# One stage of a graph network kernel: batch norm and layer norm of 100,000 rows moved from the transposed form on TensorE to the row form on VectorE and GpSimd

## The chip, the core and the metric

The kernel runs on one core of a Trainium2 chip. The metric is the device time of one execution in microseconds. Engines go by the profile's names: PE is TensorE (PEld its weight loads), DVE is VectorE, ACT is ScalarE, POOL is GpSimd, SP is SyncE, which here only issues DMAs.

## The reference, cut to what matters

A graph of N = 100,000 nodes with 96 channels and 50,000 edges goes through four residual layers, each closed by a layer norm. The change touches the end of the third:

```python
def _L2_gnn_ref(...):
    ...
    h = fused @ fus_w + fus_b
    mean = jnp.mean(h, axis=0)
    var = jnp.mean((h - mean) ** 2, axis=0)
    h = (h - mean) * jax.lax.rsqrt(var + BN_EPS) * bn_gamma + bn_beta
    return jax.nn.relu(h)
...
x = _layernorm(x + _L1_gnn_ref(...), axis=-1)
x = _layernorm(x + _L2_gnn_ref(...), axis=-1)
x = _layernorm(x + _L3_gnn_ref(...), axis=-1)
```

In the kernel `h` lies in a DRAM table `mid` when the stage begins, and the column sums for mean and variance are known. What is left is x3 = layernorm(x2 + relu(mid * a + b)), where a and b are one number per channel.

## The kernel before, in words

The kernel is a row of stages (`Phase`), each with its own buffers, its own semaphores and a barrier of all engines at its end. Nothing of one stage runs beside the next. Within a stage each engine has its own instruction stream, written in program order; semaphores tie the streams together. `Resident` holds what lives through all stages.

`batch_norm` (L2426) turns the column sums into the two numbers per channel: `coefficients`, 128 partitions x 2 x 96, the same row on every partition, and `affine`, 96 partitions x 2, one channel on each partition. It also makes `centring`, a 96 x 96 matrix (the identity minus 1/96).

The stage `cheb_norm` (built by `slot_rows`, L1818) runs two jobs together. A job works through batches of 8 x 128 rows of 96 channels: a tile is 128 partitions x 8 rows x 96 = 768 columns.

- the dense job, tag `x3` (named `cheb_norm_x_...` in the rows, since the profile drops digits), 98 batches, one for every 1024 nodes. It is a `ChannelNormRows` (L1669).
- the slots' job, tag `ends`, 49 batches, rows gathered per edge slot. It is a `NormRows` (L1623).

Each job has steps q = -2, -1, 0, ..., two per batch. `share` deals the 202 steps of the dense job over the 104 steps of the slots' job, so that each engine's stream holds one step of `ends`, then one or two of `x3`, and so on. Nothing but this dealing and the semaphores sets the order.

`Rows.vector_norm` and `scalar_norm` are the layer norm that all such jobs share. DVE at an even q centres batch q/2 - 1 (L1019 the sum of each row, L1021 the subtraction of the mean) and inverts the root of batch q/2 - 2 (L1036); at an odd q it sums the squares of batch q//2 - 1 (L1027, `vary`). ACT squares (L1060), takes the root (L1066), and, where `scaled_by_act` is set, multiplies each of the 8 rows by its inverse (L1053); otherwise DVE does (L1040). The DVE stream of a job waits for ACT's square ahead of L1027.

`ChannelNormRows` overrides the start of it. PE transposes a half tile of `mid` (L1135, four 128 x 96 blocks, so that a channel is a partition), ACT reads it from PSUM and computes relu(mid * a + b) in one instruction (L1688, the scale and the bias are one number per partition), PE multiplies by `centring` (L1143), which brings the rows back to row form with their mean taken away, and DVE adds x2 from SBUF to the product in PSUM (L1705). x2 comes out of the layer norm before and has mean zero, so nothing is left to centre, and `centre` is empty.

`NormRows` works in row form on DVE alone: mid * a (L1652), + b (L1654), relu and + x2 in one scalar_tensor_tensor (L1658), then centring and the rest as above.

SP issues the loads of batch i + 2 and then the store of batch i - 3 in the step of batch i (L905, L932); tiles are four deep (`DEPTH`). POOL issues nothing in this stage.

The stage after it, `gine1` (an `edge_pass` with a `GineRows` job, names `gine_...` and `gine_conv_...`), reads what the dense job stored.

Of the kernel before, what the change touches and what calls it, by code (L numbers as in the profile page):

```python
# [5 lines left out]
P = 128  # L6
C = 96
# [22 lines left out]
class Order:  # L30


    def __init__(self, eng, sem):
        self.eng, self.sem, self.count, self.per = eng, sem, 0, None
# [237 lines left out]
class MapScatter:  # L272
# [8 lines left out]
    def buffers(self, ph):  # L281
        self.entry = ph.sbuf("entry", [P, self.k.T, 2])
# [569 lines left out]
class Rows:  # L852
# [216 lines left out]
    def vector_setup(self, ph, dve): pass  # L1069
# [553 lines left out]
class NormRows(Rows):  # L1623
# [6 lines left out]
    def __init__(self, nc, k, tag, dense, batches, x, mid, out):  # L1630
        super().__init__(nc, k, tag, dense, batches, [("x", x), ("mid", mid)], out)

    def buffers(self, ph):
        self.row_buffers(ph)
        self.mid = self.tiles["mid"][:, :, :, 0:C]

# [5 lines left out]

    def vector_setup(self, ph, dve):
        self.norm_setup(ph, dve)

    def vector(self, ph, dve, q):
        nc, i = self.nc, q // 2
        if q % 2 == 0 and 0 <= i < self.count:
            m = i % self.DEPTH
            mid, rows = self.mid[:, m, :, :], self.rows[:, m, :, :]  # L1650
            self.landed(ph, dve, i)
            nc.vector.tensor_tensor(mid, mid, self.wide(0), ALU.mult).then_inc(self.sem(ph, "scaled"), 1)  # L1652
            dve.wait_ge(self.sem(ph, "scaled"), i + 1)
            nc.vector.tensor_tensor(mid, mid, self.wide(1), ALU.add).then_inc(self.sem(ph, "moved"), 1)  # L1654
            if i >= self.DEPTH:
                self.left(ph, dve, i - self.DEPTH)
            dve.wait_ge(self.sem(ph, "moved"), i + 1)
            nc.vector.scalar_tensor_tensor(rows, mid, 0.0, self.tiles["x"][:, m, :, 0:C], ALU.max, ALU.add)\  # L1658
              .then_inc(self.sem(ph, "filled"), 1)
        self.vector_norm(ph, dve, q)  # L1660
# [6 lines left out]


class ChannelNormRows(Linear):  # L1669

    normed, after_turn = True, "product"

    def __init__(self, nc, k, tag, dense, batches, x, mid, out, scaled_by_act):
        self.scaled_by_act = scaled_by_act
        super().__init__(nc, k, tag, dense, batches, mid, out, skip=x)

    def buffers(self, ph):
        self.linear_buffers(ph)  # L1680

    def copy(self, ph, eng, q, act):
        if not 0 <= q < 2 * self.count:
            return
        eng.wait_ge(self.sem(ph, "turned"), q + 1)
        if q >= 2:
            eng.wait_ge(self.sem(ph, self.after_turn), q - 1)
        self.nc.scalar.activation(self.turned_rows[0:C, q % 2, :, :], self.turned[q % self.banks][:, :, :], ACT.Relu,  # L1688
                                  bias=self.k.affine[:, 1:2], scale=self.k.affine[:, 0:1])\
            .then_inc(self.sem(ph, "copied"), 1)  # L1690

    def centre(self, ph, dve, i): pass

    def vector_setup(self, ph, dve):
        self.norm_setup(ph, dve)

    def vector(self, ph, dve, q):
        i, m = q // 2, q // 2 % self.DEPTH
        if 0 <= q < 2 * self.count:
            if q % 2 == 0 and i >= self.DEPTH:  # L1700
                self.left(ph, dve, i - self.DEPTH)
            g0 = q % 2 * 4
            self.landed(ph, dve, i)
            dve.wait_ge(self.sem(ph, "product"), q + 1)
            self.nc.vector.tensor_tensor(self.rows[:, m, g0:g0 + 4, :], self.product[q % self.banks][:, :, :],  # L1705
                                         self.tiles["skip"][:, m, g0:g0 + 4, 0:C], ALU.add)\
                .then_inc(self.sem(ph, "taken"), 1)
            if q % 2:
                dve.wait_ge(self.sem(ph, "taken"), q + 1)
                dve.sem_inc(self.sem(ph, "centred"), 1)  # L1710
        self.vector_norm(ph, dve, q)

    def scalar_setup(self, ph, act):
        act.wait_ge(self.sem(ph, "spare"), 1)

    def scalar(self, ph, act, q):
        self.copy(ph, act, q + 2, True)
        self.scalar_norm(ph, act, q)

    def tensor(self, ph, pe, q):  # L1720
        self.turn(ph, pe, q + 2)
        if 0 <= q < 2 * self.count:
            pe.wait_ge(self.sem(ph, "copied"), q + 1)
            self.multiply(ph, pe, q, self.turned_rows[0:C, :, :, :], self.k.centring[:, :])
# [701 lines left out]
def batch_norm(nc, k, gamma, beta):  # L2426

    with Phase(nc, "batch", ["loaded", "own", "rooted", "varied", "ready", "wide"]) as ph:
# [16 lines left out]
        def _(dve):  # L2445
# [28 lines left out]
            own.step(nc.vector.tensor_copy(k.affine[:, 0:1], square))  # L2474
            own.step(nc.vector.tensor_copy(k.affine[:, 1:2], shift))
            own.step(nc.vector.tensor_scalar(k.centring[:, :], k.ident[0:C, 0:C], -1.0 / C, None, ALU.add))
# [14 lines left out]
class Resident:  # L2491


    def __init__(self, nc, stack, N, E):
# [37 lines left out]
        self.affine = sb("affine", [C, 2])  # L2532
        self.centring = sb("centring", [C, C])


def graph_layers(nc, out, x, src, dst, edge_weight, W, b, slope, w2, b2, w3, b3, w4, b4, attn_w, attn_b,
                 fus_w, fus_b, gamma, beta, W_l0, b_l0, W_l1, b_l1, W00, b00, W01, b01, W10, b10, W11, b11):
    with ExitStack() as stack:
# [81 lines left out]
        slot_rows(nc, k, "cheb_norm", ChannelNormRows(nc, k, "x3", True, (0, batches), x2, mid, x3, True),  # L2620
# [36 lines left out]
```

## Time and profile before

| | us |
|---|---|
| three runs, median (lowest, highest) | 14903.54 (14902.41, 14905.88) |
| the profiled execution, its time | 14902.41 |
| its span | 14900.7 |
| busy PE / DVE / ACT / POOL | 5032.5 / 8526.5 / 3799.2 / 8529.7 |
| granted clock of PE, mean | 0.614 of full speed |

The span runs from the first to the last instruction of one execution; the time of the execution is 1.7 us more. Busy time is a sum over a row of stages with different limits, so no engine is busy all the time and none is the limit of the whole. The granted clock has two levels, 0.5 (1.2 GHz) and 1.0 (2.4 GHz); a number between them is a mean over both. The stage `cheb_norm` takes about 678 us of the span, from 12070.8 to 12748.8.

### The profile page before, as it was taken

What the parts mean: (1) busy time and instruction counts of PE and PEld (TensorE: products, weight loads), DVE (VectorE), ACT (ScalarE), POOL (GpSimd) and SP (SyncE); (2) the same over time, 40 slices, a digit from 0 to 9 for tenths busy, and PEclk for the clock granted to TensorE, in tenths of its full rate; (3) what the DMA queues carried; (4) which work ended last, traced back from release to release, by engine and by line L of the source; (5) the groups of instructions that cost most, each with busy time, mean ns of one, the idle gap of its engine ahead of it and who ended that gap; (6) DMA issues with size and microseconds to landing.
All of it is one profiled execution on the core that took longest, in us unless ns stands there. A gap on an engine that the chain in (4) does not pass through costs nothing. (4 is left out here: it accounts for less than half of the span.)

```text
span 14900.7 us, 104766 instructions
## 1 busy us (share of the span) xinstructions
PE 5032.5 (34%) x25061; PEld 4094.7 (27%) x25061; DVE 8526.5 (57%) x13835; ACT 3799.2 (25%) x9597; POOL 8529.7 (57%) x8672
## 2 busy tenths in 40 slices
PE   0000012000000002100015335576409976888876
PEld 0000002000000001100014334455308866666544
DVE  8860345444444445422577679776644468558765
ACT  0000011000000001100442342466402357654431
POOL 0567777777777777777227630477673410540767
PEclk9855555555555555555555555677659976899555
DMA  6200234433433344311565433344324457777753
GB/s 212 110 5 1 60 96 133 117 111 111 118 111 110 111 119 123 108 54 54 176 210 160 116 102 127 112 136 129 109 78 131 134 200 272 245 243 246 219 166 107
DMA packets 953813, 1967.82 MB, mean 132 GB/s; under 512 B 322912, under 2 KB 330957, under 8 KB 949616
## 3 DMA queue, kind: packets, MB, share of 16 engines
q1 hardware_dynamic: 674928, 1585.65, 31.2%
q0 software_dynamic: 278272, 375.46, 11.2%
q8 instruction: 207, 3.39, 0.1%
q14 instruction: 406, 3.33, 0.1%
HBM read 1192.75 MB, written 783.59 MB: 133 GB/s over the span
## 5 line engine op out<-in xcount | busy, mean ns | idle before, releaser
L724 POOL DMA_INDIRECT hop_odd_raw<-hop_table,i_hop x1176 | 1112.3, 946 | 393.6 <-issue 371.3
L724 POOL DMA_INDIRECT hop_even_raw<-hop_table,i_hop x1176 | 1112.3, 946 | 387.9 <-issue 348.5
L520 POOL DMA_INDIRECT gine_raw<-x,dst_other x392 | 380.4, 970 | 815.1 <-POOLq L89 695.9
L520 POOL DMA_INDIRECT cheb_raw<-x,i_near x392 | 445.7, 1137 | 654.3 <-POOLq L89 535.1
L520 POOL DMA_INDIRECT gine_raw<-conv,i_near x392 | 396.4, 1011 | 611.7 <-POOLq L89 492.4
L1773 POOL DMA_INDIRECT own_raw<-x,i_dst x392 | 388.0, 990 | 602.9 <-POOLq L89 483.7
L981 POOL DMA_INDIRECT mid<-cheb_slots_ends_rows,dst_end x392 | 384.0, 980 | 490.0 <-DVEq L1488 372.9
L1563 PE MATMUL cheb_slots_ends_product<-folded,b_slots_ends_turned_rows 97*128 97x292 f32 (+3 forms) x3136 | 659.6, 353 | 0.0
L1563 PE MATMUL cheb_base_product<-folded,cheb_base_turned_rows 97*128 97x292 f32 x1568 | 565.4, 517 | 180.4 <-ACT cheb_base_mixed L1517 180.4
L748 DVE TENSOR_TENSOR hop_even_rows<-hop_even_raw,hop_even_factors 128x672 f32<-128x672 f32 x168 | 144.9, 862 | 750.1 <-DMA hop_even_raw<-hop_table,i_hop 750.1
L748 DVE TENSOR_TENSOR hop_odd_rows<-hop_odd_raw,hop_odd_factors 128x672 f32<-128x672 f32 x168 | 144.9, 862 | 750.1 <-DMA hop_odd_raw<-hop_table,i_hop 750.1
L1563 PEld LDWEIGHTS cheb_slots_ends_product<-folded,b_slots_ends_turned_rows 96*128 96x128 f32 (+1 forms) x3136 | 545.4, 190 | 90.3
L520 POOL DMA_INDIRECT gcn_raw<-x,dst_other x392 | 382.6, 976 | 248.7 <-ACT gcn_rows L641 125.9
L818 PE MATMUL hop_odd_rows<-hop_odd_chain,src_carries 128*128 128x96 f32 x6 | 2.1, 450 | 1541.0 <-DVE hop_odd_chain L794 1541.0
L520 POOL DMA_INDIRECT cheb_raw<-cheb_table,i_cheb x392 | 448.2, 1143 | 129.4 <-issue 119.2
L818 PE MATMUL hop_even_rows<-hop_even_chain,src_carries 128*128 128x96 f32 x6 | 2.1, 449 | 1535.0 <-DVE hop_even_chain L794 1535.0
L981 POOL DMA_INDIRECT out_dram<-gine_slots_ends_rows,dst_end x392 | 425.5, 1086 | 157.7 <-issue 104.9
L826 ACT ACTIVATE hop_odd_keeps<-src_inner 128x672 f32<-128x672 f32 x168 | 127.7, 762 | 1361.5 <-DVE hop_odd_chain L794 1314.3
L826 ACT ACTIVATE hop_even_keeps<-src_inner 128x672 f32<-128x672 f32 x168 | 127.7, 762 | 1355.6 <-DVE hop_even_chain L794 1309.2
L292 POOL DMA_INDIRECT x_and_map<-sort_dst_entry,src_map_end x392 | 395.2, 1008 | 128.1 <-issue 127.2
L292 POOL DMA_INDIRECT x_and_map<-map_dst_entry,dst_map_end x392 | 381.7, 974 | 128.0 <-issue 127.2
L1985 POOL DMA_INDIRECT hop_sums<-hop_last_sums,src_end x392 | 384.6, 981 | 119.5 <-issue 119.5
(556 smaller groups left out, 22542.2 us busy)
## 6 DMA issues: line engine op xcount, KB each, us to landing
hop_odd_res<-hop_table SPq DMA_DIRECT2D x168, 336.0 KB
hop_table<-hop_odd_sums SPq DMA_DIRECT2D x168, 336.0 KB
hop_even_res<-hop_table SPq DMA_DIRECT2D x168, 336.0 KB
hop_table<-hop_even_sums SPq DMA_DIRECT2D x168, 336.0 KB
start_x_x<-x_and_map SPq DMA_DIRECT2D x98, 400.0 KB, 3.8
x<-start_x_rows SPq DMA_DIRECT2D x98, 400.0 KB
cheb_base_term<-x SPq DMA_DIRECT2D x98, 400.0 KB
mid<-cheb_base_rows SPq DMA_DIRECT2D x98, 400.0 KB
```

Of the source, the lines that this page charges most:

```text
L292: pool.indirect_dma_start(out=self.node_map, out_offset=bass.IndirectOffsetOnAxis(ap=side.map_end[:, t:t + 1], axis=0), in_=self.entry[:, ...
L520: pool.indirect_dma_start(out=raw_rows[:, b % RAW, g, :], out_offset=None, in_=table, in_offset=bass.IndirectOffsetOnAxis(ap=index[:, t:t ...
L724: pool.indirect_dma_start(out=raw_rows[:, b % RAW, g, :], out_offset=None, in_=table, in_offset=bass.IndirectOffsetOnAxis(ap=index[:, t:t ...
L748: nc.vector.tensor_tensor(by_channel(b).rearrange("p c t -> p t c"), raw[:, b % RAW, :, :], spread(weights[:, at], C), ALU.mult).then_inc( ...
L818: nc.tensor.matmul(carried, side.carries[:, :], chain[:, (batches - 1) % LINES, :, EDGE - 1], start=True, stop=True).then_inc(s["carried"], 1)
L826: nc.scalar.activation(keeps[:, b % LINES, :, :], side.inner[:, b * EDGE:(b + 1) * EDGE].unsqueeze(1).to_broadcast([P, C, EDGE]), ACT.Copy ...
L981: pool.indirect_dma_start(out=table, out_offset=bass.IndirectOffsetOnAxis(ap=side.end[:, t:t + 1], axis=0), in_=self.wide_rows[:, m, g, :] ...
L1563: ins = nc.tensor.matmul(into[:, start - self.low:], self.turned_rows[0:rows, q % 2, j, c, :], self.k.folded[0:rows, power, start:MIX], st ...
L1773: pool.indirect_dma_start(out=raw[:, b % RAW, g, :], out_offset=None, in_=table, in_offset=bass.IndirectOffsetOnAxis(ap=index[:, t:t + 1], ...
L1985: pool.indirect_dma_start(out=self.out, out_offset=bass.IndirectOffsetOnAxis(ap=ph.edge["side"].end[:, t:t + 1], axis=0), in_=ph.edge["sum ...
```

## The change

The dense job of `cheb_norm` becomes a `NormRows` with `by_pool=True`, and `ChannelNormRows` with all it needed (`affine`, `centring`) is removed. With `by_pool` the multiplication by a runs on POOL (`pool_run`, new for this class), the shift b is copied once into PSUM, DVE adds it from there, and the last scaling stays on ACT. PE and the two ACT copies per batch are no longer used by the job.

```diff
-    def __init__(self, nc, k, tag, dense, batches, x, mid, out):
+    def __init__(self, nc, k, tag, dense, batches, x, mid, out, by_pool=False):
+        self.by_pool, self.scaled_by_act = by_pool, by_pool
         super().__init__(nc, k, tag, dense, batches, [("x", x), ("mid", mid)], out)
     def buffers(self, ph):
         self.row_buffers(ph)
         self.mid = self.tiles["mid"][:, :, :, 0:C]
+        if self.by_pool:
+            self.shift = ph.psum(f"{self.tag}_shift", [P, 512])[:, 0:C]
...
+    def pool_run(self, ph, pool):
+        if self.by_pool:
+            for i in range(self.count):
+                mid = self.mid[:, i % self.DEPTH, :, :]
+                self.landed(ph, pool, i)
+                self.nc.gpsimd.tensor_tensor(mid, mid, self.wide(0), ALU.mult).then_inc(self.sem(ph, "scaled"), 1)
+
     def vector_setup(self, ph, dve):
         self.norm_setup(ph, dve)
+        if self.by_pool:
+            self.own.step(self.nc.vector.tensor_copy(self.shift, self.k.coefficients[:, 1, :]))
+            self.own.wait()
     def vector(self, ph, dve, q):
...
             m = i % self.DEPTH
+            shift = self.shift.unsqueeze(1).to_broadcast([P, self.GROUP, C]) if self.by_pool else self.wide(1)
             mid, rows = self.mid[:, m, :, :], self.rows[:, m, :, :]
             self.landed(ph, dve, i)
-            nc.vector.tensor_tensor(mid, mid, self.wide(0), ALU.mult).then_inc(self.sem(ph, "scaled"), 1)
+            if not self.by_pool:
+                nc.vector.tensor_tensor(mid, mid, self.wide(0), ALU.mult).then_inc(self.sem(ph, "scaled"), 1)
             dve.wait_ge(self.sem(ph, "scaled"), i + 1)
-            nc.vector.tensor_tensor(mid, mid, self.wide(1), ALU.add).then_inc(self.sem(ph, "moved"), 1)
+            nc.vector.tensor_tensor(mid, mid, shift, ALU.add).then_inc(self.sem(ph, "moved"), 1)
...
-class ChannelNormRows(Linear):
...
-            own.step(nc.vector.tensor_copy(k.affine[:, 0:1], square))
-            own.step(nc.vector.tensor_copy(k.affine[:, 1:2], shift))
-            own.step(nc.vector.tensor_scalar(k.centring[:, :], k.ident[0:C, 0:C], -1.0 / C, None, ALU.add))
...
-        slot_rows(nc, k, "cheb_norm", ChannelNormRows(nc, k, "x3", True, (0, batches), x2, mid, x3, True),
+        slot_rows(nc, k, "cheb_norm", NormRows(nc, k, "x3", True, (0, batches), x2, mid, x3, by_pool=True),
                   (NormRows(nc, k, "ends", False, slots, x2_slots, mid_slots, x3_slots),))
```

DVE in the middle of `cheb_norm`, before: one odd and one even step of the slots' job with two batches of the dense job between and behind them.

```order
L1652 TENSOR_TENSOR cheb_norm_ends_mid<-cheb_norm_ends_mid,coefficients 128x8x96
L1654 TENSOR_TENSOR cheb_norm_ends_mid<-cheb_norm_ends_mid,coefficients 128x8x96
L1658 SCALAR_TENSOR_TENSOR cheb_norm_ends_rows<-cheb_norm_ends_mid,cheb_norm_ends_x 128x768
L1019 TENSOR_REDUCE cheb_norm_ends_total<-cheb_norm_ends_rows 128x8
L1021 SCALAR_TENSOR_TENSOR cheb_norm_ends_rows<-cheb_norm_ends_total,cheb_norm_ends_rows 128x768
L1036 RECIPROCAL cheb_norm_ends_inverse<-cheb_norm_ends_root 128x8
L1040 TENSOR_TENSOR cheb_norm_ends_rows<-cheb_norm_ends_rows,cheb_norm_ends_inverse 128x768
L1705 TENSOR_TENSOR cheb_norm_x_rows<-cheb_norm_x_product,cheb_norm_x_skip 128x384
L1036 RECIPROCAL cheb_norm_x_inverse<-cheb_norm_x_root 128x8
L1705 TENSOR_TENSOR cheb_norm_x_rows<-cheb_norm_x_product,cheb_norm_x_skip 128x384
L1027 TENSOR_REDUCE cheb_norm_x_spread<-cheb_norm_x_square 128x8
L1027 TENSOR_REDUCE cheb_norm_ends_spread<-cheb_norm_ends_square 128x8
```

The same stretch of DVE in the changed kernel (its line numbers are those of the new file: L1667 is the multiplication, L1669 the addition, L1673 the scalar_tensor_tensor).

```order
L1667 TENSOR_TENSOR cheb_norm_ends_mid<-cheb_norm_ends_mid,coefficients 128x8x96
L1669 TENSOR_TENSOR cheb_norm_ends_mid<-cheb_norm_ends_mid,coefficients 128x8x96
L1673 SCALAR_TENSOR_TENSOR cheb_norm_ends_rows<-cheb_norm_ends_mid,cheb_norm_ends_x 128x768
L1019 TENSOR_REDUCE cheb_norm_ends_total<-cheb_norm_ends_rows 128x8
L1021 SCALAR_TENSOR_TENSOR cheb_norm_ends_rows<-cheb_norm_ends_total,cheb_norm_ends_rows 128x768
L1036 RECIPROCAL cheb_norm_ends_inverse<-cheb_norm_ends_root 128x8
L1040 TENSOR_TENSOR cheb_norm_ends_rows<-cheb_norm_ends_rows,cheb_norm_ends_inverse 128x768
L1669 TENSOR_TENSOR cheb_norm_x_mid<-cheb_norm_x_mid,cheb_norm_x_shift 128x8x96
L1673 SCALAR_TENSOR_TENSOR cheb_norm_x_rows<-cheb_norm_x_mid,cheb_norm_x_x 128x768
L1019 TENSOR_REDUCE cheb_norm_x_total<-cheb_norm_x_rows 128x8
L1021 SCALAR_TENSOR_TENSOR cheb_norm_x_rows<-cheb_norm_x_total,cheb_norm_x_rows 128x768
L1036 RECIPROCAL cheb_norm_x_inverse<-cheb_norm_x_root 128x8
```

Behind the last row stands the variance sum of the dense job, L1027 `cheb_norm_x_spread`, directly after the reciprocal. That is so for 46 of the 98 variance sums of the dense job; ahead of 26 stands the variance sum of the slots' job, ahead of 25 the slots' scaling L1040, ahead of one a centring. The dense batch has two half-width additions and no centring before, and four full-width instructions in their place now.

POOL, from the scatter of the stage before to the gathers of the stage after, in the changed kernel.

```order
L981 DMA mid<-cheb_slots_ends_rows,dst_end 100352x100 x392
L86 UNCONDITIONAL_BRANCH
L88 ISA x2
L1797 UNCONDITIONAL_BRANCH
L1651 TENSOR_TENSOR cheb_norm_x_mid<-cheb_norm_x_mid,coefficients 128x8x96 x98
L86 UNCONDITIONAL_BRANCH
L88 ISA
```

The 98 multiplications are new; nothing of POOL stood between the two stages. SP's loads of the stage keep their number and sizes.

## Rows read from the trace of the kernel before

**Rows 1.** Timeline around the stage: start us, length us, engine, line, operation.

```profile
12070.77 0.06 DVE L999 MEMSET cheb_norm_x_eps<- 128x1 f32 x1 [1.00 <-PEq L89]
12075.45 1.94 PE L1135 MATMUL cheb_norm_x_turned<-ident,cheb_norm_x_x 128*96 128x128 f32 x8 [6.31 <-DMA cheb_norm_x_skip<-x]
...
12740.28 0.20 DVE L1036 RECIPROCAL cheb_norm_x_inverse<-cheb_norm_x_root 128x8 f32<-128x8 f32 x1 [1.82 <-ACT cheb_norm_x_root L1066]
12748.78 0.14 DVE L555 MEMSET gine_bridge<- 128x96 f32 x1 [7.22 <-PEq L89]
```

**Rows 2.** Stretches: `cheb_norm` and `gine1`; busy us (x instructions), clock, DMA share, GB/s.

```profile
12076.00:12745.00 669.00, 466.19 (x2351) 444.32 (x2349) 525.45 (x784) 483.65 (x1274) 0.00 (x0) 0.60 0.76 264
12749.00:13270.00 521.00, 471.83 (x2746) 352.13 (x2746) 284.43 (x701) 319.88 (x618) 380.40 (x392) 0.91 0.79 258
```

**Rows 3.** Waits of `cheb_norm`: who waited for whom, us in total, times, longest.

```profile
PE cheb_norm_x_turned L1135 <- ACT cheb_norm_x_turned_rows L1688: 168.7, 64, 5.4
DVE cheb_norm_x_rows L1705 <- PE cheb_norm_x_product L1143: 74.1, 71, 4.1
PE gine_conv_turned L1135 <- DMA gine_conv_x<-x: 22.7, 1, 22.7
```

**Rows 4.** Groups of `cheb_norm` by form: count, busy us, mean ns, idle before.

```profile
L1688 ACT ACTIVATE cheb_norm_x_turned_rows<-cheb_norm_x_turned,affine 96x512 f32<-96x512 f32 x193 | 147.7, 765 | 11.8 <-PE cheb_norm_x_product L1143 11.7
L1705 DVE TENSOR_TENSOR cheb_norm_x_rows<-cheb_norm_x_product,cheb_norm_x_skip 128x384 f32<-128x384 f32 x195 | 106.6, 547 | 74.1 <-PE cheb_norm_x_product L1143 74.1
L1658 DVE SCALAR_TENSOR_TENSOR cheb_norm_ends_rows<-cheb_norm_ends_mid,cheb_norm_ends_x 128x768 f32<-128x768 f32 x49 | 46.9, 958 | 4.8
L1040 DVE TENSOR_TENSOR cheb_norm_ends_rows<-cheb_norm_ends_rows,cheb_norm_ends_inverse 128x768 f32<-128x768 f32 x49 | 46.9, 957 | 1.7
L1019 DVE TENSOR_REDUCE cheb_norm_ends_total<-cheb_norm_ends_rows 128x8 f32<-128x768 f32 x49 | 46.3, 945 | 0.0
```

**Rows 5.** Timeline of DVE in the `start` stage, one batch.

```profile
7439.97 0.95 DVE L1019 TENSOR_REDUCE start_x_total<-start_x_rows 128x8 f32<-128x768 f32 x1
7440.95 0.96 DVE L1021 SCALAR_TENSOR_TENSOR start_x_rows<-start_x_total,start_x_rows 128x768 f32<-128x768 f32 x1
7441.83 0.19 DVE L1036 RECIPROCAL start_x_inverse<-start_x_root 128x8 f32<-128x8 f32 x1
7442.82 0.95 DVE L1027 TENSOR_REDUCE start_x_spread<-start_x_square 128x8 f32<-128x768 f32 x1 [0.80 <-ACT start_x_square L1060]
7443.69 0.95 DVE L1606 SCALAR_TENSOR_TENSOR start_x_rows<-start_x_sums,start_x_x 128x768 f32<-128x768 f32 x1
7444.56 0.17 DVE L1609 COPY start_x_rows<-start_x_x 128x32 f32<-128x32 f32 x1
```

**Rows 6.** Waits of the `start` stage.

```profile
DVE start_x_spread L1027 <- ACT start_x_square L1060: 78.1, 98, 1.0
```

**Rows 7.** Timeline of DVE in `cheb_norm`: a reciprocal's step, a batch of the slots' job.

```profile
12302.28 0.19 DVE L1036 RECIPROCAL cheb_norm_x_inverse<-cheb_norm_x_root 128x8 f32<-128x8 f32 x1
12302.39 0.50 DVE L1705 TENSOR_TENSOR cheb_norm_x_rows<-cheb_norm_x_product,cheb_norm_x_skip 128x384 f32<-128x384 f32 x1
...
12309.37 0.95 DVE L1652 TENSOR_TENSOR cheb_norm_ends_mid<-cheb_norm_ends_mid,coefficients 128x768 f32<-128x768 f32 x1
12310.35 0.96 DVE L1654 TENSOR_TENSOR cheb_norm_ends_mid<-cheb_norm_ends_mid,coefficients 128x768 f32<-128x768 f32 x1
12311.42 0.96 DVE L1658 SCALAR_TENSOR_TENSOR cheb_norm_ends_rows<-cheb_norm_ends_mid,cheb_norm_ends_x 128x768 f32<-128x768 f32 x1
...
12315.25 0.55 DVE L1705 TENSOR_TENSOR cheb_norm_x_rows<-cheb_norm_x_product,cheb_norm_x_skip 128x384 f32<-128x384 f32 x1
```

**Rows 8.** A POOL copy from the groups; a DMA issue (KB each, us to landing).

```profile
L287 POOL COPY sort_dst_entry<-edge_row 128x392 f32<-128x392 f32 x1 | 0.5, 532 | 0.0
start_x_x<-x_and_map SPq DMA_DIRECT2D x98, 400.0 KB, 3.8
```

**Rows 9.** Stretch of `gine_base`, columns as in rows 2.

```profile
13790.00:14310.00 520.00, 408.71 (x1360) 277.97 (x1360) 415.26 (x843) 239.12 (x517) 381.83 (x377) 0.55 0.69 214
```

More of the change, by code:

```diff
@@ L1666, in scalar @@
         self.scalar_norm(ph, act, q)
-class ChannelNormRows(Linear):
[L1673 to L1724, printed above, removed]
 def share(job, step, steps):
@@ L2531, in __init__ @@
         self.coefficients = sb("coefficients", [P, 2, C])
-        self.affine = sb("affine", [C, 2])
-        self.centring = sb("centring", [C, C])
 def graph_layers(nc, out, x, src, dst, edge_weight, W, b, slope, w2, b2, w3, b3, w4, b4, attn_w, attn_b,
```

## The prediction

> **What bounds the kernel now.** I read the views in this order. The page first: no engine is busy over the whole span, so the kernel is a row of stages with different limits, and only the stage that the change touches can be asked. That is `cheb_norm`, from the first DVE instruction after the barrier at 12070.77 us to the first one of the next stage at 12748.78 us, 678 us in all [rows 1]. The stretches by window come next: in its 669 us of work DVE is busy 525 us, ACT 484, PE 466 (at a granted clock of 0.60), POOL nothing [rows 2]. The waits say why none is full: PE's transposes wait for ACT's copies (168.7 us), DVE's additions for PE's products (74.1 us) [rows 3]. So today the stage is a ring PE, ACT, PE, DVE with DVE the nearest to full. One batch of the dense job takes 669/98 = 6.8 us.
>
> **What goes.** Per dense batch: PE's 8 transposes and 16 product matmuls, ACT's 2 copies of 765 ns and DVE's 2 additions of 547 ns [rows 4]. Of these only DVE's 196 x 0.547 = 107 us matter, because DVE is what will bound the stage; the time freed on ACT (150 us) and PE becomes slack. Three small DVE instructions in `batch_norm` go and one small copy to PSUM comes: under 0.5 us either way, nothing.
>
> **What comes on DVE.** Per dense batch one add (mid + shift), one scalar_tensor_tensor, one sum and one centring, all 768 columns wide. The same forms stand in the rows of before at 945 to 958 ns [rows 4], but the step from one start to the next is what counts, so I build the batch from steps.
>
> The `start` stage runs the same dense norm loop (98 batches, last scaling on ACT) without POOL, PE or a second job. Its row of starts gives sum to centring 0.98 us, centring to reciprocal 0.88, reciprocal to variance sum 0.99, variance sum to scalar_tensor_tensor 0.87, and that one to its follower 0.87: 4.59 us [rows 5]. The 0.99 holds a wait of 0.80 us for ACT's square of the batch just centred, 78.1 us over the stage's 98 batches [rows 6]. The wait comes when no other work stands between centring and variance sum. In the instruction order of the changed kernel (the second excerpt of the change's section) 46 of 98 variance sums of the dense job follow their reciprocal directly; before the other 52 stands an instruction of the slots' job (or, once, a centring), and there I count 0.11 us for the reciprocal, the step at 12302.28 [rows 7]. The add with its wait for `moved` I price at 1.0 us, between the 0.98 and 1.07 of the two dependent steps of the slots' job [rows 7]; that one operand is now in PSUM I bound by 0.96 us (same columns from SBUF) and by 2 x 0.547 = 1.09 us (the two half-width additions that read PSUM today), so the sum may be 98 x 0.1 = 10 us higher. So:
>
> - with the wait 4.59 + 1.0 = 5.59 us, 46 times: 257 us
> - without it 5.59 - 0.88 = 4.71 us, 52 times: 245 us
> - the slots' job is unchanged: from 12309.37 to 12315.25 is 5.88 us [rows 7], and 0.87 for its variance sum, 6.75 us, 49 times: 331 us
>
> DVE's chain is 833 us long, against 669 now: DVE becomes the only bound. At the head the first data is there at 12075.45, 4.7 us after the start, as now, and POOL's first multiply (about 1.6 us, below) comes ahead of the first add; at the tail the last reciprocal of the dense job to the next stage is 8.5 us, as now [rows 1]. 833 + 4.7 + 1.6 + 8.5 = 848 us against 678: **+170 us**.
>
> Is anything else late? ACT's work falls from 484 us to about 335 in a longer stage and it gets the square at once. DMA moves the same bytes, at 264 GB/s now [rows 2] and slower then. On SP, the step of batch i loads batch i+2 (after `filled` of i-2) and then stores i-3, which waits for ACT's scaling of i-3 and holds back the load of i+3. ACT does that scaling while DVE is at batch i-1 or i, so the held load still goes out more than two batches (17 us of DVE chain) before DVE needs it, and one of this size landed in 3.8 us in the `start` stage [rows 8]. POOL's 98 multiplies have 8.5 us each. DVE's add waits for `scaled`, and with it everything on DVE queues behind POOL, but POOL works ahead, as soon as the load has landed; cover 12 us or more, price nothing.
>
> **POOL beside DVE.** This is the term that the trace does not show: in no stage does POOL run an arithmetic instruction with two SBUF tensors beside DVE. Length of one: POOL's COPY of 392 columns took 0.532 us [rows 8], so 1.04 us for 768 columns, and at most twice that, 2.08, if the two tensors are read one after the other. I take the middle, 1.6 us. What it takes from DVE: at least nothing (the two never meet), at most its whole length, 98 x 2.08 = 204 us. If the two engines keep each other out while both read a second SBUF tensor, DVE loses only what is not covered by its instructions with one SBUF tensor: the variance sum followed by the add (shift now in PSUM) is 1.9 us and covers all of a multiply, the sum alone 0.98 us leaves 0.6, and a multiply that gets in between two of the others costs 1.6. About 4.5 of the 8.5 large instructions in 8.5 us have two SBUF tensors (scalar_tensor_tensor and centring of the dense batch, and five of the slots' job every other batch), so each of the three cases is about as likely as the others. I take the middle one, 98 x 0.6 = **59 us**, and keep 0 and 204 for the range.
>
> On this the Trainium skill has a rule, "SBUF — State Buffer", section Who interferes with whom: a VectorE instruction with two SBUF inputs contends with a GpSimd instruction that reads SBUF, and whichever comes first has the shared port for its whole length. The same skill's "GPSIMD Engine Reference", section 3.1, has 4497 ns for a two-input add of 2048 fp32 columns; scaled to 768 that would be 1.69 us (an estimate), and the fullest loss by it 98 x 1.69 = 166 us. No row here shows either.
>
> The sum: the profiled execution took 14902.4 us (span 14900.7), 1.1 us under the median of the three runs, which is noise. 14902.4 + 170 + 59 = 15131, so **15130 us**, 1.5% slower.
>
> **The rivals.**
> 1. POOL costs DVE nothing: 14902.4 + 170 = 15072 us. For it: POOL takes at most a fifth of the stage. Against: half of DVE's large instructions have a second SBUF tensor. Chance 0.25.
> 2. POOL and DVE exclude each other fully and POOL gets in between any two DVE instructions: 98 x 1.6 to 2.08 us is 157 to 204, so 15230 to 15276 us. For it: DVE has no idle time left that would absorb it, except 46 waits of 0.8 us. Against: the loads that release POOL are issued in step with DVE, so it may fall in a harmless place each time. Chance 0.17. The rule quoted above would lead here.
> 3. The next stage (`gine`) starts with a cold PE and stays at 1.2 GHz. It is at granted 0.91 now; the like stage `gine_base` stays at 0.55, with 408.7 us of PE for 49 batches, 8.3 us each [rows 9]. 98 x 8.3 = 817 us against 521: about +296, 15430 us. Against it: PE is idle before that stage now as well, 22.7 us [rows 3], and climbs within the stage; its work is not touched. Chance 0.05.
> 4. Not slower: DVE's fixed cost per instruction disappears between neighbours. 384 more columns cost 957 - 547 = 410 ns [rows 4], so 768 columns are 0.82 us net; 5 x 98 + 7 x 49 = 833 large instructions at 0.82 are 683 us, plus 15 for head and tail 698, +20 us, or 14922 us, inside what counts as no change. It decides from the point where a step falls from about 0.93 to 0.83 us. Against: independent neighbours already start 0.08 us before the end of the one before them, and never more [rows 5, 7]. Chance 0.03.
> 5. POOL becomes the bound, if its multiply takes over 8.5 us: four times the upper bound above. That is in the small remainder.
>
> **Numbers.** Forecast 0.47, rivals 0.25, 0.17, 0.05, 0.03, rest 0.03. The range reaches down to rival 1 with some room for shorter steps (15055) and up into rival 2 (15240). About 0.2%, 30 us, is what a measurement of this kernel can tell from no change; only rival 4 and part of the rest fall below: faster 0.02, same 0.03, slower 0.95.
>
> **What would show it.** The stage lasts about 905 us; DVE busy over 85% of it at every window; 98 POOL instructions of 1.6 us or more; 46 or so waits of the variance sum for ACT's square, 0.8 us each; ACT and PE waits on each other gone; PE at nothing in this stage. Sharing shows as means above 0.96 us for the scalar_tensor_tensor and centring, or as gaps ahead of them that no semaphore explains, while the sums (one SBUF tensor) stay at 0.95. A stage of 678 us or less, or a `gine` stage off 521 us, would break the argument.

## The result and the profile after

The changed kernel takes 15155.26 us (median of 4 runs, 15152.29 to 15157.25), the kernel before 14904.34 us on the same chip (4 runs, 14902.41 to 14905.88): 251 us slower, ratio 1.0169 with a 95% interval of 1.0154 to 1.0183. Forecast were 15130 us, +229, and a range of 15055 to 15240. The same two kernels on another chip gave 15154.6 and 14906.08 us, +248.5 (below).

The profiled execution of the changed kernel has a span of 15156.7 us, against 14900.7. First its timeline at both ends of the stage; columns are start us, length us, engine, line, operation, and in brackets the idle time before and what ended it.

```profile
12069.92 0.06 DVE L999 MEMSET cheb_norm_x_eps<- 128x1 f32 x1 [1.14 <-PEq L89]
...
13001.94 0.14 DVE L555 MEMSET gine_bridge<- 128x96 f32 x1 [7.57 <-PEq L89]
```

These two rows answer to the first and last of [rows 1]. The stage is 13001.94 - 12069.92 = 932.0 us long; it was 678.0. That is +254.0 of the span's +256.0. What stands behind the stage takes 15156.7 - 13001.94 = 2154.8 us, against 2151.9; what stands ahead of it 0.8 us less. So the whole change of the time lies in the one stage.

The stretches by window, with the columns of [rows 2]:

```profile
12075.00:12995.00 920.00, 0.00 (x0) 0.00 (x0) 855.20 (x980) 362.44 (x1077) 190.51 (x98) 0.50 0.56 192
13000.00:13520.00 520.00, 471.38 (x2731) 352.07 (x2732) 282.17 (x697) 318.32 (x614) 380.77 (x392) 0.90 0.78 258
14041.00:14561.00 520.00, 411.83 (x1360) 280.46 (x1360) 417.25 (x846) 239.14 (x517) 383.41 (x378) 0.54 0.68 214
```

DVE is busy 93% of the stage, where it was at 525 of 669 us; PE does nothing, ACT has slack (362 us busy, where the prediction had about 335), DMA moves 192 GB/s instead of 264. The stage behind it (`gine1`, second row) has the granted clock of 0.90 that it had before (0.91), though PE now came to it after 938 us of idle, and `gine_base` (third row) still its 0.54: rival 3 did not happen.

The groups of the stage by form in the changed kernel (count, busy us, mean ns, idle us before), to be read against [rows 4]:

```profile
L1651 POOL TENSOR_TENSOR cheb_norm_x_mid<-cheb_norm_x_mid,coefficients 128x768 f32<-128x768 f32 x98 | 190.7, 1947 | 721.4 <-DMA cheb_norm_x_mid<-mid 721.4
L1673 DVE SCALAR_TENSOR_TENSOR cheb_norm_x_rows<-cheb_norm_x_mid,cheb_norm_x_x 128x768 f32<-128x768 f32 x98 | 133.9, 1366 | 9.9
L1021 DVE SCALAR_TENSOR_TENSOR cheb_norm_x_rows<-cheb_norm_x_total,cheb_norm_x_rows 128x768 f32<-128x768 f32 x98 | 97.1, 991 | 3.3
L1669 DVE TENSOR_TENSOR cheb_norm_x_mid<-cheb_norm_x_mid,cheb_norm_x_shift 128x768 f32<-128x768 f32 x98 | 92.5, 944 | 6.4 <-POOL cheb_norm_x_mid L1651 6.4
L1019 DVE TENSOR_REDUCE cheb_norm_x_total<-cheb_norm_x_rows 128x8 f32<-128x768 f32 x98 | 92.4, 942 | 0.0
L1021 DVE SCALAR_TENSOR_TENSOR cheb_norm_ends_rows<-cheb_norm_ends_total,cheb_norm_ends_rows 128x768 f32<-128x768 f32 x49 | 68.3, 1395 | 1.7
L1040 DVE TENSOR_TENSOR cheb_norm_ends_rows<-cheb_norm_ends_rows,cheb_norm_ends_inverse 128x768 f32<-128x768 f32 x48 | 58.5, 1218 | 1.6
L1673 DVE SCALAR_TENSOR_TENSOR cheb_norm_ends_rows<-cheb_norm_ends_mid,cheb_norm_ends_x 128x768 f32<-128x768 f32 x49 | 46.9, 958 | 4.8
```

Read the means. The forms with one SBUF tensor are where they were: the row sum at 942 ns, the add with its shift in PSUM at 944. Of those with two, four are longer than their own length of 957 or 958 ns: the dense scalar_tensor_tensor by 0.409 us (98 times, 40.1 us), the slots' centring by 0.437 (49 times, 21.4), the slots' scaling by 0.260 (48 times, 12.5), the dense centring by 0.033 (98 times, 3.2). Together 77 us: that is what POOL costs DVE, and it is no idle time in any view but longer instructions.

The waits of the stage (who waited for whom, us, times, longest):

```profile
POOL cheb_norm_x_mid L1651 <- DMA cheb_norm_x_mid<-mid: 721.4, 96, 22.1
DVE cheb_norm_x_spread L1027 <- ACT cheb_norm_x_square L1060: 37.6, 47, 1.0
DVE cheb_norm_x_mid L1669 <- POOL cheb_norm_x_mid L1651: 6.4, 1, 6.4
```

DVE waited once for POOL, at the head, and 47 times for ACT's square, 0.8 us each.

How one meeting looks, in the timeline of DVE and POOL in the middle of the stage:

```profile
12399.44 0.95 DVE L1669 TENSOR_TENSOR cheb_norm_x_mid<-cheb_norm_x_mid,cheb_norm_x_shift 128x768 f32<-128x768 f32 x1
12399.70 1.81 POOL L1651 TENSOR_TENSOR cheb_norm_x_mid<-cheb_norm_x_mid,coefficients 128x768 f32<-128x768 f32 x1 [2.10 <-DMA cheb_norm_x_mid<-mid]
12400.49 1.84 DVE L1673 SCALAR_TENSOR_TENSOR cheb_norm_x_rows<-cheb_norm_x_mid,cheb_norm_x_x 128x768 f32<-128x768 f32 x1
...
12415.38 0.94 DVE L1019 TENSOR_REDUCE cheb_norm_ends_total<-cheb_norm_ends_rows 128x8 f32<-128x768 f32 x1
12416.19 1.80 POOL L1651 TENSOR_TENSOR cheb_norm_x_mid<-cheb_norm_x_mid,coefficients 128x768 f32<-128x768 f32 x1 [14.68 <-DMA cheb_norm_x_mid<-mid]
12416.35 2.45 DVE L1021 SCALAR_TENSOR_TENSOR cheb_norm_ends_rows<-cheb_norm_ends_total,cheb_norm_ends_rows 128x768 f32<-128x768 f32 x1
12418.73 0.19 DVE L1036 RECIPROCAL cheb_norm_ends_inverse<-cheb_norm_ends_root 128x8 f32<-128x8 f32 x1
```

The multiply starts at 12399.70 beside the add and leaves it its 0.95 us. The scalar_tensor_tensor starts at 12400.49, and the multiply ends at 12401.51; the scalar_tensor_tensor ends at 12402.33, 0.82 us later. At 12416.19 the multiply is 0.16 us ahead of a centring; it ends at 12417.99 and the centring at 12418.80, again 0.81 us later. 0.82 us is what 768 columns take alone (a step of 384 columns costs 410 ns, [rows 4]). So in both meetings DVE did none of its columns while POOL was at work, and all of them after it. Not every multiply meets DVE so: about one in six of the 98 lengthens no DVE instruction, and the dearest cost 1.5 to 1.6 us.

### The profile page after: what moved, and what is told of

Its sections match the earlier page's. It is cut to its first block and busy times, and to the rows that moved or that the text cites. A ratio compares the mean times of both kernels' runs of the same rounds, so it can differ in the third digit from the quotient of the medians.

```text
span 15156.7 us, 99573 instructions
## 1 busy us (share of the span) xinstructions
PE 4571.5 (30%) x22709; PEld 3654.3 (24%) x22709; DVE 8857.6 (58%) x14029; ACT 3678.8 (24%) x9401; POOL 8719.5 (58%) x8770
## 5 line engine op out<-in xcount | busy, mean ns | idle before, releaser
L1651 POOL TENSOR_TENSOR cheb_norm_x_mid<-cheb_norm_x_mid,coefficients 128x768 f32<-128x768 f32 x98 | 190.7, 1947 | 721.4 <-DMA cheb_norm_x_mid<-mid 721.4
```

The lines of the kernel that those rows point to most:

```text
L1651: self.nc.gpsimd.tensor_tensor(mid, mid, self.wide(0), ALU.mult).then_inc(self.sem(ph, "scaled"), 1)
```

## The experiments

The chips differ by up to 20 us in the time of the kernel before, so each kernel is read as a difference to the kernel before on its own chip. "The stage" is read from two rows of the trace as above. The changed kernel's stage was 932.0 us on one chip and 13004.3 - 12070.2 = 934.1 us on another, so lengths of the stage can be compared to about 2 us; differences of whole times have 95% intervals of about 25 us either way where four runs were taken. First the four that take the changed kernel apart.

**Without POOL's multiply.**

```diff
-                self.nc.gpsimd.tensor_tensor(mid, mid, self.wide(0), ALU.mult).then_inc(self.sem(ph, "scaled"), 1)
+                pass
...
-            dve.wait_ge(self.sem(ph, "scaled"), i + 1)
+            if not self.by_pool:
+                dve.wait_ge(self.sem(ph, "scaled"), i + 1)
```

> The changed kernel without POOL's 98 multiplications and without DVE's wait for them; the scale per channel is left out of the dense job. Theory 1 (POOL's multiply and a DVE instruction with two SBUF tensors shut each other out): the stretches of the profile of the changed kernel go, 98 x (1.366 - 0.957) for the dense scalar_tensor_tensor, 98 x 0.034 for its centring, 49 x 0.437 for the slots' centring, 48 x 0.26 for the slots' scaling, together 77 us, and the first multiply's 1.8 us: 15155 - 79 = 15076 us, the stage 853 us, every full-width DVE form back at 0.94 to 0.96 us. Theory 2 (POOL costs nothing; the stage is long only because of DVE's steps): 15153 us.

Measured: 15055.69 us against 14885.54, +170 (ratio 1.0116, 1.0099 to 1.0133), where theory 1 said 15076 - 14904 = +172 and theory 2 +249. The stage is 12908.6 - 12055.5 = 853.1 us, forecast there 853. The groups of the stage by form:

```profile
L1674 DVE SCALAR_TENSOR_TENSOR cheb_norm_x_rows<-cheb_norm_x_mid,cheb_norm_x_x 128x768 f32<-128x768 f32 x98 | 93.9, 959 | 10.3 <-DVE cheb_norm_x_mid L1670 0.5
L1027 DVE TENSOR_REDUCE cheb_norm_x_spread<-cheb_norm_x_square 128x8 f32<-128x768 f32 x98 | 93.2, 951 | 37.6 <-ACT cheb_norm_x_square L1060 37.6
L1021 DVE SCALAR_TENSOR_TENSOR cheb_norm_ends_rows<-cheb_norm_ends_total,cheb_norm_ends_rows 128x768 f32<-128x768 f32 x49 | 46.9, 958 | 1.7
```

The 1366 and 1395 ns are back at 959 and 958, and the 37.6 us of waits are untouched. The change's cost splits into 170 us of DVE's own work and its waits, and 79 us of stage that POOL brings (932.0 - 853.1).

**POOL writes and does not read.**

```diff
-                self.nc.gpsimd.tensor_tensor(mid, mid, self.wide(0), ALU.mult).then_inc(self.sem(ph, "scaled"), 1)
+                if i:
+                    pool.wait_ge(self.sem(ph, "scaled"), i)
+                self.nc.gpsimd.memset(self.scrap[:, :], 0.0).then_inc(self.sem(ph, "scaled"), 1)
```

> As the changed kernel, but POOL fills a scratch tile of 1920 columns (about 1.7 us, as long as the multiply) where it multiplied, so it writes SBUF and reads none of it; the scale per channel is left out. If the two engines share only the way in which SBUF is read: the DVE forms at 0.94 to 0.96 us, 15077 us. If any use of SBUF by POOL shuts DVE out: the stretches stay, about 15150 us.

Measured: 15056.91 us, +171 (1.0115, 1.0098 to 1.0131), the stage 12911.8 - 12057.2 = 854.6 us. The groups by form:

```profile
L1654 POOL MEMSET cheb_norm_x_scrap<- 128x1920 f32 x98 | 166.3, 1697 | 669.3 <-DMA cheb_norm_x_mid<-mid 669.3
L1676 DVE SCALAR_TENSOR_TENSOR cheb_norm_x_rows<-cheb_norm_x_mid,cheb_norm_x_x 128x768 f32<-128x768 f32 x98 | 93.9, 959 | 9.9
L1021 DVE SCALAR_TENSOR_TENSOR cheb_norm_ends_rows<-cheb_norm_ends_total,cheb_norm_ends_rows 128x768 f32<-128x768 f32 x49 | 46.9, 957 | 1.7
```

98 POOL instructions of 1.70 us, released by the same loads, cost DVE nothing. So it is what the multiply does beyond being busy and writing SBUF that shuts DVE out, and that is reading it. The multiply reads two SBUF tensors and the memset none; a POOL instruction that reads one was not run.

**The shift from SBUF.**

```diff
-            shift = self.shift.unsqueeze(1).to_broadcast([P, self.GROUP, C]) if self.by_pool else self.wide(1)
+            shift = self.shift.unsqueeze(1).to_broadcast([P, self.GROUP, C]) if False else self.wide(1)
```

> The changed kernel with the shift read from SBUF (coefficients) instead of PSUM, nothing else. Theory 1: the dense add now has two SBUF tensors, so a multiply running beside it holds it up as well, and the safe window after the variance sum shrinks from 1.9 to 0.9 us: the add's mean rises from 0.944 to 1.2 us or more, some of the stretch of the scalar_tensor_tensor behind it goes, net +10 to +50 us, 15165 to 15205. Theory 2 (no shutting out): 15155 within 10.

Measured: 15181.28 us, +296 (1.0196, 1.0179 to 1.0213), so 45 us on top of the change; the stage 13037.2 - 12060.5 = 976.7 us. The groups by form:

```profile
L1669 DVE TENSOR_TENSOR cheb_norm_x_mid<-cheb_norm_x_mid,coefficients 128x768 f32<-128x768 f32 x98 | 154.4, 1576 | 8.1 <-POOL cheb_norm_x_mid L1651 8.1
L1673 DVE SCALAR_TENSOR_TENSOR cheb_norm_x_rows<-cheb_norm_x_mid,cheb_norm_x_x 128x768 f32<-128x768 f32 x98 | 116.7, 1191 | 9.9
```

The add goes from 944 to 1576 ns by nothing but the place of a 96-column row that it reads. The detour of the shift through PSUM is worth 45 us here.

**The multiply on DVE too.**

```diff
-            if not self.by_pool:
+            if True:
                 nc.vector.tensor_tensor(mid, mid, self.wide(0), ALU.mult).then_inc(self.sem(ph, "scaled"), 1)
```

(and POOL's multiply is taken out)

> The changed kernel with the dense multiplication on DVE too (POOL idle in the stage). DVE gets 98 more instructions of 0.98 us from start to start, 96 us. Theory 1: it loses the 77 us of stretch and the 1.8 us at the head: 15155 + 96 - 79 = 15172 us, so moving the multiply to POOL bought only 17 of 96 us. Theory 2: 15251 us.

Measured: 15150.14 us, +265 (1.0177, 1.016 to 1.0194), the stage 13006.6 - 12057.6 = 949.0 us. Theory 1 said 15172 - 14904 = +268 and by that a stage of 932 + 96 - 79 = 949. POOL takes 96 us of work from DVE and costs it 77 to 79 in the doing; what is left of the offload is 17 us of the stage (949.0 - 932.0). The two whole times, +265 and +251, are too close to tell apart by themselves.

**The same multiply at another moment.**

```diff
                 self.landed(ph, pool, i)
+                if i >= 2:
+                    pool.wait_ge(self.sem(ph, "centred"), i - 1)
```

> The changed kernel with one more wait on POOL: the multiply of batch i starts only when DVE has centred batch i-2. Behind a centring DVE has a reciprocal, then in 46 of 98 cases a wait of 0.8 us and the variance sum (0.87), together 1.86 us, long enough for a multiply of 1.80; in about 26 cases two variance sums and the add; in about 26 the slots' multiplication with two SBUF tensors. Theory 1 (shutting out, whose price depends on where the multiply falls): only the last kind costs, 26 x 1.7 = 44 us instead of 77, so the changed kernel's 251 us over the kernel before become about 217 (205 to 230), and the dense scalar_tensor_tensor is back at 0.96 us. Rival (the price is the same wherever it falls, 98 x 0.79): 251 within 10.

Measured: 15108.17 us against 14888.96, +219 (1.0146, 1.0129 to 1.0162), the stage 12967.3 - 12068.0 = 899.3 us. The groups by form:

```profile
L1675 DVE SCALAR_TENSOR_TENSOR cheb_norm_x_rows<-cheb_norm_x_mid,cheb_norm_x_x 128x768 f32<-128x768 f32 x98 | 93.9, 958 | 9.9
L1671 DVE TENSOR_TENSOR cheb_norm_ends_mid<-cheb_norm_ends_mid,coefficients 128x768 f32<-128x768 f32 x49 | 82.5, 1685 | 1.7
```

One of its meetings in the timeline:

```profile
12221.30 0.91 DVE L1669 TENSOR_TENSOR cheb_norm_ends_mid<-cheb_norm_ends_mid,coefficients 128x768 f32<-128x768 f32 x1
12221.41 2.46 POOL L1653 TENSOR_TENSOR cheb_norm_x_mid<-cheb_norm_x_mid,coefficients 128x768 f32<-128x768 f32 x1 [4.12 <-DVE cheb_norm_x_rows L1021]
12222.24 2.44 DVE L1671 TENSOR_TENSOR cheb_norm_ends_mid<-cheb_norm_ends_mid,coefficients 128x768 f32<-128x768 f32 x1
```

A wait added makes the stage 33 us shorter. The dense scalar_tensor_tensor is at 958 ns again, and the one form that still pays is the slots' add, 49 x 0.727 = 36 us; 25 of the 49 keep their length and 24 are 1.48 us longer. In those 24 cases the multiply on POOL comes due when DVE has just begun the slots' multiplication (0.11 us before, in the rows above). DVE, which was first, takes its 0.91 us undisturbed, and POOL is the one held up, 2.46 us instead of 1.81; then POOL holds up the add behind it, which ends 0.81 us after POOL. I had named the slots' multiplication itself as the victim and 44 us; the size was near, the place one instruction off. DVE's waits for POOL rose from 6.4 to 13.1 us. The price depends on where the multiply falls, as theory 1 has it.

**Centring ahead of the add.**

```diff
+        if self.by_pool:
+            self.vector_norm(ph, dve, q)
         if q % 2 == 0 and 0 <= i < self.count:
...
-        self.vector_norm(ph, dve, q)
+        if not self.by_pool:
+            self.vector_norm(ph, dve, q)
```

> The changed kernel with DVE's centring of batch i-1 and reciprocal of i-2 moved ahead of the add and scalar_tensor_tensor of batch i, so that these stand between centring and variance sum. If the 47 waits for ACT's square (37.6 us) are on the chain: they go, and the time falls by 38 us less or more what the other meeting places of POOL and DVE make of it (another 20 us either way), so 193 to 233 us over the kernel before. If ACT is late elsewhere and the wait moves: no change, 251.

Measured: 15097.95 us, +209 (1.0141, 1.0124 to 1.0158), the stage 12949.3 - 12056.8 = 892.5 us, 39.5 us shorter. The waits for ACT's square are gone from the list of waits, and the dense centring now pays what the scalar_tensor_tensor paid (1408 ns and 969). What POOL costs DVE stays about the same: 0.450 us on 98 dense centrings, 0.394 on 49 slots' scalings and 0.313 on 49 slots' centrings are 79 us, with 4 more on other forms. So the gain is the waits, and the 46 waits that the order of the changed kernel showed were on the chain.

The next one was meant for the kernel before.

**ACT's stream in another order.**

```diff
         for b in range(steps):
-            for job in jobs:
+            for job in (reversed(jobs) if ph.name == "cheb_norm" else jobs):
                 for q in share(job, b, steps):
                     job.scalar(ph, act, q)
```

> The kernel before with one change in this stage: ACT's stream takes the dense job's step ahead of the slots' step. Today ACT waits 166 us for the slots' centring on DVE ahead of its square, and the dense copies that PE needs queue behind that wait. If this holds the ring up: DVE's 74 us of waits for PE's product shrink by half or more and the kernel is 20 to 60 us faster than before. Rival (the ring's own latency, copy to product to addition, is the limit): within 10 us of before.

Measured: 15047.20 us, 158 us slower than before (1.0106, 1.0089 to 1.0123); the stage 12896.6 - 12056.1 = 840.5 us. I had the order of the jobs the wrong way round, here and in the description of the kernel ahead of the prediction: `slot_rows` gets the dense job first, so the stage has 202 steps with one step of the dense job each, and the 104 steps of the slots' job are dealt over them. The edit therefore put the slots' step ahead of the dense one, the opposite of its words. The counts of instructions and their order, on which the prediction rests, were read from the instruction order itself and stand. The miss shows what such an order is worth; waits of this stage:

```profile
PE cheb_norm_x_turned L1135 <- ACT cheb_norm_x_turned_rows L1688: 308.8, 140, 7.4
ACT cheb_norm_ends_square L1060 <- DVE cheb_norm_ends_rows L1021: 261.1, 49, 5.8
DVE cheb_norm_x_inverse L1036 <- ACT cheb_norm_x_root L1066: 129.3, 97, 3.4
```

PE's wait for copies was 168.7 us [rows 3] and is 308.8: ACT stands in front of the slots' square until DVE has centred, and the dense copy and root queue behind it. DVE's own waits say where the 162 us of stage come from. Those of the whole stage in the kernel before ([rows 3] leaves out its head, and so has 74.1 for the first):

```profile
DVE cheb_norm_x_rows L1705 <- PE cheb_norm_x_product L1143: 83.6, 72, 9.5
DVE cheb_norm_x_inverse L1036 <- ACT cheb_norm_x_root L1066: 34.0, 66, 1.8
```

The wait for ACT's root grew from 34.0 to 129.3 us, the one for ACT's square from 7.0 to 48.8, the one for PE's product from 83.6 to 108.1: 162 us together. Most of the loss is thus DVE waiting for ACT itself, and only 25 us of it reach DVE through PE.

**The copy ahead of the wait, and more banks.** Three kernels from that, all changes to the kernel before: ACT's stream with the dense copy first, then the slots' step of one step earlier, then the dense norm; four PSUM banks instead of two; both.

```diff
+        if ph.name == "cheb_norm":
+            dense, ends = jobs
+            for b in range(steps + 1):
+                now = share(dense, b, steps) if b < steps else ()
+                for q in now:
+                    dense.copy(ph, act, q + 2, True)
+                for q in (share(ends, b - 1, steps) if b else ()):
+                    ends.scalar(ph, act, q)
+                for q in now:
+                    dense.scalar_norm(ph, act, q)
+            return
```

```diff
-        super().__init__(nc, k, tag, dense, batches, mid, out, skip=x)
+        super().__init__(nc, k, tag, dense, batches, mid, out, skip=x, banks=4)
```

> The kernel before, with ACT's stream in this stage ordered as: the dense job's copy, then the slots' step of one step earlier, then the dense job's norm. In the run before this one the slots' steps had been moved ahead of the dense step they follow, and the stage grew by the copies that stood behind ACT's wait for the slots' centring. Theory: the order of the wait for the slots' centring and the copy sets this stage; here the copies stand ahead of the wait, PE gets the next half tile during DVE's 5.9 us of slots' work, and of DVE's 74 us of waits for products more than half go: 30 to 80 us faster than before. Rival: PE cannot use it with two product banks, within 10 us of before.

> The kernel before with four PSUM banks each for the turned rows and the products instead of two. If PE is held up by full product banks: 20 to 60 us faster. If it is held up by missing copies (PE's transposes wait 169 us for ACT's copies): within 15 us of before, at most a little faster, since a transpose then need not wait for the copy two half tiles before.

> Both together. Floor: DVE's own work, about 98 x 2.15 + 49 x 6.75 = 541 us, and 12 us of head and tail, so 125 us under today's 678. Expected 50 to 110 us faster than before; if the bytes are the limit (1.18 MB per batch and table set, 174 MB, moved at 264 GB/s today against 280 at best in the next stage) only 40.

Measured against 14889.64 us (25 runs): the order 14861.3, -28 (0.9982, 0.9972 to 0.9991); the banks 14877.61, -12 (0.9995, 0.9985 to 1.0004, which holds no change); both 14859.31, -30 (0.998, 0.997 to 0.9989). The stages are 655.1, 667.7 and 644.3 us. The first is just under the low end of what I expected, the third clearly under it (50 to 110, or 40 if the bytes were the limit). The first also gains in another place than I had said. DVE's waits for products, of which more than half were to go, are 84.3 us where they were 83.6; what fell is its wait for ACT's root, from 34.0 to 10.2 us, and for the square, from 7.0 to 1.9. With the banks alone it is the other way round: the waits for products fall to 49.2 us and those for the root rise to 55.4. Waits of the third:

```profile
PE cheb_norm_x_turned L1135 <- DMA cheb_norm_x_skip<-x: 152.5, 54, 6.5
ACT cheb_norm_ends_square L1060 <- DVE cheb_norm_ends_rows L1021: 124.5, 49, 2.9
DVE cheb_norm_x_rows L1705 <- PE cheb_norm_x_product L1143: 64.4, 50, 9.8
```

PE no longer waits for ACT's copies but for loads, and DVE's wait for products fell only from 83.6 to 64.4 us.

**Loads three batches ahead, and the changed kernel again.** The first is the third kernel above with `LEAD = 3` for the dense job.

> copy_ahead_banks4 with the dense job's loads issued three batches ahead instead of two. In copy_ahead_banks4 PE's transposes wait 152 us for loads. If the loads are late because they are issued late: DVE's remaining 64 us of waits for products halve and the kernel is 50 to 70 us faster than before instead of 30. If the DMA engines themselves are the limit (79% busy, 279 GB/s, with three streams): within 10 us of copy_ahead_banks4, that is 20 to 40 us faster than before.

> The changed kernel once more, on another chip, since the chips differ by 15 to 20 us in absolute time: if differences to the kernel before carry over from chip to chip, it is again 251 us slower, within 6; then the experiments on other chips can be read as differences to their own runs of before.

Measured against 14906.08 us (10 runs): 14861.57, -44.5 us (ratio 0.9968, 0.9957 to 0.9979), the stage 12703.1 - 12069.8 = 633.3 us. The window of this stage:

```profile
12076.00:12700.00 624.00, 497.95 (x2345) 462.92 (x2344) 519.73 (x784) 480.68 (x1274) 0.00 (x0) 0.54 0.83 283
```

It is the fastest kernel of this study, 0.3% under the kernel before. The gain lies between my two expectations (50 to 70 if the loads were issued late, 20 to 40 if the DMA engines were the limit), and its interval, 31 to 64 us, touches both. The waits of this stage say more:

```profile
PE cheb_norm_x_turned L1135 <- DMA cheb_norm_x_skip<-x: 8.2, 3, 6.0
DVE cheb_norm_x_rows L1706 <- DMA x<-cheb_norm_x_rows: 37.7, 24, 3.5
DVE cheb_norm_x_rows L1706 <- PE cheb_norm_x_product L1143: 15.9, 5, 9.8
```

PE's wait for loads fell from 152.5 to 8.2 us and DVE's wait for products from 64.4 to 15.9, so the loads had been late because they were issued late. The gain stayed small because another wait took their place: DVE now waits 37.7 us for the stores that empty its buffers of rows. Whether these are late by their place in SP's stream or because DMA is at 83% and 283 GB/s is open. The stage is 11 us shorter than with two batches of lead. The changed kernel came out 248.5 us slower on this chip, as expected within 3 us.

## Why the prediction was right, and where it was not

- **The stage and its bound: right.** DVE is the only bound, the rest of the program is unmoved (+2.9 us behind the stage), ACT's and PE's freed time brought nothing.
- **DVE's chain: right, 7 us short.** Forecast 848 - 1.6 = 846 us without POOL, measured 853.1. The mis-sized term is the add's step. I priced it at 1.0 us; the step from 12399.44 to 12400.49 above is 1.05, 98 x 0.05 = 5 us. From the fifth batch on the scalar_tensor_tensor waits for two semaphores, the add's and the one that says that the tile's old rows are stored. In the first four batches, which have only the add's, the step is 0.98 or 0.99 us; from the fifth on it is 1.04 or 1.05 throughout, so the second wait adds some 0.06 us, though DVE never stands waiting for a store here. The nearest row had it: the slots' scalar_tensor_tensor behind the same kind of add started 1.07 us after it in [rows 7], and I took the middle with a step of another form. That the operand lies in PSUM cost nothing (944 ns).
- **The waits for ACT's square: right.** 46 forecast from the order, 47 measured, 0.8 us each, 37.6 us in all. The experiment that filled the gap took 39.5 us off the stage.
- **POOL beside DVE: the mechanism right, the size too small.** 59 us forecast, 77 measured (79 with the head). The mis-sized term is the loss per multiply, 0.6 us forecast and 77 / 98 = 0.79 measured. It was 1.6 us of multiply less 0.98 us of covering sum. A multiply takes 1.80 us alone (1.95 on average, since DVE holds it up as well), and 1.80 - 0.98 = 0.82 would have given 80 us. That the middle case alone comes so near is partly luck: nothing in the prediction derived that it stands for the average of three cases that it called equally likely, and the real losses run from nothing to 1.6 us. Nor are the cases drawn evenly. 40 of the 77 us fall on the dense scalar_tensor_tensor, of which 49 of 98 are lengthened: about a third of the multiplies start beside the add in front of it and a fifth beside the slots' scaling ahead of that add. The timed kernel shows that the same 98 multiplies can cost about 36 us.
- **The rule of the Trainium skill** ("SBUF — State Buffer", Who interferes with whom): the trace agrees in each of its parts that a run here touches. Two SBUF inputs against a reading POOL instruction: 1366 ns instead of 958. One SBUF input: 944. POOL writing only: 959. And whichever is first keeps the port for its whole length: POOL in the meetings that end at 12402.33 and 12418.80 above, DVE in the one at 12221.30 of the timed kernel. The 1.69 us that the prediction scaled from the Trainium skill's "GPSIMD Engine Reference", section 3.1, was 0.11 under the 1.80 measured.
- **Rival 1** (POOL costs nothing, 15072) is excluded by the kernel without POOL, 79 us shorter in the stage. **Rival 2** (full exclusion) had the right mechanism and overstated the price, since a multiply often lies beside one-input instructions. The prediction said that exclusion leads to this rival, but its own middle case is the same exclusion with part of each multiply covered. **Rivals 3 to 5** did not occur: clock 0.90 in the next stage, independent steps at 0.87 us as before, and POOL with 721 us of waiting for loads.

## What to carry to other kernels

Before work goes to POOL, count the DVE instructions beside it that read two SBUF tensors: here a multiply that costs DVE 0.98 us when it does it itself cost 0.79 us when POOL did it. What helps is to let DVE read one operand from PSUM (45 us here) and to release POOL where DVE has one-input work (33 us). And where an in-order engine serves two jobs, put what other engines are waiting for ahead of its own waits: the order of one stream moved this stage by 162 us one way and 23 the other.

## What the runs showed that I had not expected

- POOL's share of a conflict is invisible as waiting. DVE's idle time in the list of waits is the same 37.6 us for ACT's square with POOL (932.0 us stage) and without it (853.1); the 77 us are in the mean of four forms. Only a comparison of means, or the fastest instruction of a form (957 ns) against its mean (1366), finds them.
- The shift row read from SBUF is 96 columns repeated over 768, the smallest operand of the stage, and it makes the add 0.63 us longer as soon as POOL reads beside it.
- The kernel before was less tight than it looked. Its stage of 678.0 us came down to 633.3 us with the same instructions, by their order on ACT, two more banks of each kind and a longer lead. With more banks alone DVE's wait for products shrank and that for ACT's root grew; with the longer lead the waits for loads went and waits for stores came.
